# A recommender kernel: turning tile 2 earlier, looking up 8 fields instead of 10 with matmuls, and another order of the prologue

**Trace summary.** One profiled execution on the slowest core, in us unless ns is written; L12 is line 12 of the kernel. 1 busy time (PEld: TensorE's weight loads), 2 busy tenths in 40 slices (PEclk: granted clock), 3 DMA queues, 4 the chain that ended last, 5 costly groups with the idle time before them and its releaser, 6 DMA issues.

```text
span 457.9 us, 9612 instructions
## 1 busy us (share of the span) xinstructions
PE 427.5 (93%) x4208; PEld 400.4 (87%) x4208; DVE 198.7 (43%) x276; ACT 144.2 (31%) x191; POOL 230.2 (50%) x220
## 2 busy tenths in 40 slices
PE   2799899999972999999999999999999999999988
PEld 1465898899872999999999999999999999999977
DVE  0388672761303552376046804572356426433100
ACT  1553055201540133333233423323331343203211
POOL 5777787877777777787778577730000000000000
PEclk9987899999995699999999999999999999999989
DMA  7932631450016320652056203620162006300000
GB/s 247 388 133 54 165 92 26 132 151 8 8 34 193 102 63 8 175 147 65 8 133 181 72 7 91 199 67 29 52 194 65 1 15 183 115 1 1 1 1 0
DMA packets 20608, 41.31 MB, mean 90 GB/s; under 512 B 7870, under 2 KB 11493, under 8 KB 20438
## 3 DMA queue, kind: packets, MB, share of 16 engines
q1 hardware_dynamic: 13014, 37.49, 26.7%
q0 software_dynamic: 6912, 1.78, 4.0%
q10 hardware_dynamic: 640, 1.42, 0.9%
HBM read 14.31 MB, written 0.00 MB: 31 GB/s over the span
## 4 chain that ended last, share of the span: by engine, by line
PE 86%; ACT 2%; DVE 2%; SPq 1%; DMA 1%; issue 0%; ACTq 0%
PE h1t_ps L690 43%; PE top_ps L732 16%; PE gram_ps L722 8%; PE work_ps L805 3%; PE work_ps L786 3%; PE top_ps L749 3%; PE work_ps L797 2%; PE gram_ps L703 2%; PE top_ps L741 1%; PE top_ps L742 1%; SPq L253 1%; DVE prods L558 1%; DMA source_sb<-x_sb 1%; PE top_ps L756 1%; PE work_ps L710 1%; ACT thrice_sb L384 1%
## 5 line engine op out<-in xcount | busy, mean ns | idle before, releaser
L324 POOL DMA_INDIRECT rows_sb<-tbl,ids_sb x216 | 230.0, 1065 | 72.1 <-issue 65.2
L690 PE MATMUL h1t_ps<-w_sb,prods 117*128 117x128 f32 x1736 | 216.6, 280 | 12.2 <-DVE prods L558 12.0
L690 PEld LDWEIGHTS h1t_ps<-w_sb,prods 117*128 117x128 f32 x1736 | 204.2, 194 | 18.0 <-issue 8.8
L558 DVE TENSOR_TENSOR prods<-source_sb,x_sb 117x512 f32<-117x512 f32 x64 | 58.9, 953 | 63.3 <-PE h1t_ps L690 35.5
L732 PE MATMUL top_ps<-gram,w_sb 128*128 128x128 f32 x624 | 72.7, 279 | 1.4 <-ACT gram L357 1.4
L732 PEld LDWEIGHTS top_ps<-gram,w_sb 128*128 128x128 f32 x624 | 71.9, 196 | 1.5 <-ACT gram L357 1.5
L357 ACT ACTIVATE gram<-gram_ps 128x1280 f32<-128x1280 f32 x32 | 39.6, 1236 | 70.6 <-PE gram_ps L722 70.6
L558 DVE TENSOR_TENSOR prods<-source_sb 117x1024 f32<-117x1024 f32 x64 | 58.4, 953 | 0.0
L346 ACT ACTIVATE h1t_sb<-h1t_ps 128x512 f32<-128x512 f32 x31 | 18.5, 597 | 98.3 <-PE h1t_ps L690 95.3
L722 PE MATMUL gram_ps<-spread,h1t_sb 32*128 32x80 f32 x1024 | 37.2, 283 | 0.7 <-ACT h1t_sb L346 0.7
L722 PEld LDWEIGHTS gram_ps<-spread,h1t_sb 32*128 32x128 f32 x1024 | 32.3, 190 | 4.7 <-ACT h1t_sb L346 0.9
(11 more groups left out here) (73 smaller groups left out, 283.6 us busy)
## 6 DMA issues: line engine op xcount, KB each, us to landing
source_sb<-x_sb SPq DMA_DIRECT2D x154, 156.0 KB
hot_near<-hot_ids SPq DMA_DIRECT2D x6, 640.0 KB, 3.9
rows_sb<-tbl,ids_sb POOLq DMA_INDIRECT x216, 6.2
w_sb<-w SPq DMA_DIRECT2D x1, 2496.0 KB, 17.8
source_sb<-x_sb SPq DMA_DIRECT2D x22, 78.0 KB
prods<-hot_ids SPq DMA_DIRECT2D x2, 640.0 KB, 7.9
prods<-hot_ids SPq DMA_DIRECT2D x2, 512.0 KB, 9.1
hot_tab_sb<-hot_tab ACTq DMA_DIRECT2D x1, 644.0 KB, 10.9
```

Of the source, the lines that this page charges most:

```text
L324: pool.indirect_dma_start(rows_sb[t % 2][:, f, :], None, tables[f], bass.IndirectOffsetOnAxis(ap=ids_sb[:, t, f:f + 1], axis=0))\
L558: dve.tensor_tensor(to[0:ROWS, k:k + many, :], part[0:ROWS, low:low + many, :], one.to_broadcast([ROWS, many, CHUNK]), ALU.mult).then_inc( ...
L690: last = pe.matmul(h1t_ps[n % 2][:, g, :], at, w0_sb[0:rows_of(k), k, :], start=(k == 0), stop=(k == NP - 1))
```

**Timings so far.**

| what | value |
|---|---|
| median of three runs | 463.38 us (463.33 to 466.09) |
| the profiled execution's own time | 459.69 us |
| its span | 457.9 us |
| TensorE matmul, busy | 427.5 us (93%) |
| VectorE, busy | 198.7 us (43%) |
| ScalarE, busy | 144.2 us (31%) |
| GpSimd, busy | 230.2 us (50%) |

**Reference program.**

```python
e = jnp.stack([tbl_0[ids[:, 0]], ..., tbl_38[ids[:, 38]]], axis=1)        # (1024, 39, 16)
x0 = h = e
outs = []
for W in (L0_rec_W0, L0_rec_W1):                                          # 128 outputs each
    Hout, P, _ = W.shape
    Wr = W[:, :, 0].reshape(Hout, x0.shape[1], h.shape[1])
    h = jnp.einsum('bfd,bqd,hfq->bhd', x0, h, Wr)
    outs.append(h)
z = jnp.sum(jnp.concatenate(outs, axis=1), axis=2)                        # (1024, 256)
h = jnp.concatenate([z, dense_ctx], axis=1)                               # (1024, 272)
h = jnp.maximum(h @ W_top1 + b_top1, 0.0)
h = jnp.maximum(h @ W_top2 + b_top2, 0.0)
y = h @ W_top3
```

**Modification.** From tile 2 on, fields 0 to 7 instead of 0 to 9 are looked up on TensorE, in two groups instead of three, and GpSimd gathers the other 31 instead of 29. Tile 2 is tripled in chunk 0 of tile 1 and turned in the four slots of its chunk 1, as the later tiles are. In the prologue, the squares for the look-ups of tiles 0 and 1 come before all copies of the context's products on ScalarE, and TensorE runs the whole look-up of tile 0 before the context's matmuls.

```diff
--- before.py
+++ after.py
@@ -48,6 +48,8 @@
 HOT_FIRST = 18
 HOT_EARLY = 2
 HOT_GROUPS = ((0, 4), (4, 8), (8, 10))
+STEADY = 8
+STEADY_GROUPS = HOT_GROUPS[:2]
 FIRST_GROUPS = ((10, 13), (13, 16), (16, 18))
 
 
@@ -126,7 +128,7 @@
         m2_sb = sb("m2_sb", [128, M2 // 128, BT])
         y_sb = sb("y_sb", [1, BATCH])
 
-        hot_near = sb("hot_near", [128, HOT, BT])
+        hot_near = sb("hot_near", [128, STEADY, BT])
         hot_tab8_sb = sb("hot_tab8_sb", [128, HOT, D * DEEP8])
         hot_tab10_sb = sb("hot_tab10_sb", [128, HOT_FIRST - HOT, D * DEEP10 + 1])
         hot_numbers_sb = sb("hot_numbers_sb", [128, 2 + DEEP10])
@@ -217,14 +219,14 @@
 
         def hot_count(t):
 
-            return len(groups_first) * min(t + 1, HOT_EARLY) + len(HOT_GROUPS) * max(t + 1 - HOT_EARLY, 0)
+            return len(groups_first) * min(t + 1, HOT_EARLY) + len(STEADY_GROUPS) * max(t + 1 - HOT_EARLY, 0)
 
         def gathers(t):
 
-            return 16 * sum(LATE if u < SPLIT_TILES else F - HOT for u in range(t % 2, t + 1, 2))
+            return 16 * sum(LATE if u < SPLIT_TILES else F - STEADY for u in range(t % 2, t + 1, 2))
 
         def soon_gathers(t):
-            return 16 * (SOON - (HOT_FIRST if t < HOT_EARLY else HOT))
+            return 16 * (SOON - (HOT_FIRST if t < HOT_EARLY else STEADY))
 
         def hot_slots(t, c):
 
@@ -232,12 +234,7 @@
 
         def lot_slot(t, c, slot):
 
-            if t + 1 < TILES:
-                if t == 1:
-                    return {(2, 3): 0, (3, 0): 1, (3, 1): 2, (3, 2): 3}.get((c, slot))
-                if t > 1 and c == 1:
-                    return slot
-            return None
+            return slot if 1 <= t < TILES - 1 and c == 1 else None
 
         @block.sync
         def _(sp):
@@ -245,7 +242,7 @@
                 if t > HOT_EARLY:
                     sp.wait_ge(hot_brought, hot_count(t - 1))
                 sp.dma_start(hot_near[:, :, :].rearrange("p f b -> p (f b)").bitcast(i32),
-                             hot_ids[t:t + 1, 0:HOT * BT].to_broadcast([128, HOT * BT]))\
+                             hot_ids[t:t + 1, 0:STEADY * BT].to_broadcast([128, STEADY * BT]))\
                   .then_inc(hot_ids_loaded[t % 2], 16)
 
             def bring_source(t, h, j, g, shift):
@@ -333,7 +330,7 @@
             pool.wait_ge(ids_loaded, 16)
             for t in range(HOT_EARLY, TILES):
                 pool.wait_ge(rows_tripled, 2 * (t - 1))
-                for f in range(HOT, F):
+                for f in range(STEADY, F):
                     gather(t, f)
 
         @block.scalar
@@ -441,7 +438,7 @@
 
             def measure_near(t):
                 act.wait_ge(hot_ids_loaded[t % 2], 16 * (t // 2 + 1))
-                measure(hot_near, 0, HOT, 0)
+                measure(hot_near, 0, STEADY, 0)
 
             def measure_first(t):
                 act.wait_ge(hot_ids_loaded[t], 16)
@@ -458,13 +455,11 @@
             act.activation(spread[:, :, :, F:FO].rearrange("p g s o -> p g (s o)"),
                            own_sb[:, :].rearrange("p (g s) -> p g s", g=1).to_broadcast([128, CHUNKS * GROUPS, 2]),
                            ACT.Copy).then_inc(w0_ready, 1)
-            act.wait_ge(ctx_loaded, 16 * 3)
-            for m in range(M1 // 128 // 2):
-                copy_given(m)
             act.wait_ge(numbers_loaded, 16)
             for t in range(HOT_EARLY):
                 measure_first(t)
-            for m in range(M1 // 128 // 2, M1 // 128):
+            act.wait_ge(ctx_loaded, 16 * 3)
+            for m in range(M1 // 128):
                 copy_given(m)
             triple_part(0, False)
             triple_part(0, True)
@@ -497,9 +492,6 @@
                         relu_m2(t - 1)
                     elif c == 3:
                         copy_y(t - 1)
-                if t == 1 and c == 2:
-                    triple_part(t + 1, False)
-                    triple_part(t + 1, True)
                 for slot in (1, 2):
                     if lots[slot] is not None:
                         copy_lot(t + 1, lots[slot], work_ps[:, :])
@@ -513,7 +505,10 @@
                     copy_lot(t + 1, lots[3], work_ps[:, :])
                 if c == 1 and t >= 1:
                     relu_m1(t - 1)
-                if c == 0 and SPLIT_TILES <= t + 1 < TILES:
+                if c == 0 and HOT_EARLY <= t + 1 < SPLIT_TILES:
+                    triple_part(t + 1, False)
+                    triple_part(t + 1, True)
+                elif c == 0 and SPLIT_TILES <= t + 1 < TILES:
                     triple_rows(t + 1, 0)
                     triple_rows(t + 1, 1)
                 if c == 2 and t + 2 < TILES:
@@ -669,12 +664,12 @@
                 if hot_slots(t, c):
                     if t == 1:
                         dve.wait_ge(hot_pick_ready, 4 * HOT_EARLY + 1)
-                    for i in range(len(HOT_GROUPS)):
+                    for i in range(len(STEADY_GROUPS)):
                         pick8_rows(t + 1, i, hot_count(t) + i + 1, work_ps)
                 if c == 1 and t >= 1:
                     add_given(t - 1, [top_ps])
                 if c == 2 and t + 2 < TILES:
-                    near_is_one(hot_near, 0, HOT, DEEP8, 2 * HOT_EARLY + 1 + t)
+                    near_is_one(hot_near, 0, STEADY, DEEP8, 2 * HOT_EARLY + 1 + t)
             add_given(TILES - 1, last_m1_ps)
 
         @block.tensor
@@ -836,12 +831,10 @@
                               ctx_sb[:, BATCH // 2 * half:BATCH // 2 * (half + 1)], start=True, stop=True)\
                       .then_inc(given_ready, 1)
 
-            pe.wait_ge(ctx_loaded, 16 * 3)
-            for m in range(M1 // 128 // 2):
-                given(m)
             first_eight(0)
             first_ten(0)
-            for m in range(M1 // 128 // 2, M1 // 128):
+            pe.wait_ge(ctx_loaded, 16 * 3)
+            for m in range(M1 // 128):
                 given(m)
             first_eight(1)
             first_ten(1)
@@ -894,7 +887,7 @@
                 for slot in (1, 2, 3):
                     if slot > 1 and n >= 1:
                         layer1(n, slot)
-                    if hot:
+                    if hot and slot <= len(STEADY_GROUPS):
                         if slot == 1:
                             pe.wait_ge(hot_made, 2 * HOT_EARLY + t)
                             pe.wait_ge(spread_ready, n // 2 + 1)
```

**Forecast.** TensorE was taken to bound the kernel. Terms: +3.2 later turning, -16.3 hole, -2.2 look-ups, about -1.1 late triple, together -16.4 us; plus 3 us half clock gives -13.4, so 450.0 us from 463.38, range 445.0 to 456.0 us.

**Outcome.** The kernel now needs 5.4% less time.

The changed kernel takes 438.23 us (median of four runs, 436.54 to 441.16) against 463.36 us before, a ratio of 0.946 with a 95% interval of 0.940 to 0.952.

What follows compares the result with a forecast made beforehand.

Steps and rivals of the forecast that it cites:

- the hole between tiles 1 and 2: TensorE before tile 2's first products: waits and half clock worth 10.8 + 5.5 = 16.3 us, removed by turning in chunk 1.
- a new wait of 5.7 us for the gathers: Turning of tile 2: TensorE ready at 104.6 us, last gather landing at 109.4, turning starting at about 110.3.
- the later start of the turning: Turning of tile 2 in tile 1: at 110.3 instead of 107.1 us, moving the end by +3.2 us.
- Half clock behind the new wait, 3 us: After tile 2's turning: 3 us added for a stretch at half clock, with 0 to 5.5 possible.
- The prologue's gain dies in the wait for the gathers: Prologue to tile 2's turning: about 2 us quicker, all lost in the new wait for tile 2's gathers.
- Fewer look-ups, 2.2 us: Behind tile 2's turning: five later look-up groups of 0.45 us each fall away, -2.2 us.
- Later tiles hold: Tile 3: the 104th gather lands near 149 us, TensorE wants the tile near 160 us, so no wait.
- The base: Whole kernel: the 13.4 us gain was taken from 463.38 us, giving 450.0 us.

**Why the prediction was wrong in size and right in direction.**

**The main cause.** The gain comes from the hole between tiles 1 and 2. With tile 2 turned in the last chunks of tile 1, TensorE stood still for 5.72 and 5.05 us ahead of tile 2's first products, because VectorE was waiting for the copies into `source_sb`:

```profile
139.84 0.69 DVE L558 TENSOR_TENSOR prods<-source_sb,x_sb 117x512 f32<-117x512 f32 x1 [11.68 <-DMA source_sb<-x_sb]
140.68 0.77 PE L690 MATMUL h1t_ps<-w_sb,prods 117*128 117x128 f32 x2 [5.72 <-DVE prods L558]
145.21 1.23 DVE L558 TENSOR_TENSOR prods<-source_sb,x_sb 117x1024 f32<-117x1024 f32 x1 [4.68 <-DMA source_sb<-x_sb]
146.50 3.21 PE L690 MATMUL h1t_ps<-w_sb,prods 117*128 117x128 f32 x12 [5.05 <-DVE prods L558]
```

The clock was granted at 0.50, which is 1.2 of 2.4 GHz, and the matmuls in and behind the hole took 6.0 us longer than at full clock. With nothing but the turning moved to chunk 1, the kernel took 443.28 us against 459.95 us, 16.7 us less. With the turning put back alone, the changed kernel took 456.61 us instead of about 438.5 us. The prediction priced the hole at 10.8 us of waits and 5.5 us of half clock. This step was right; the terms measured 10.8 + 6.0.

**The step that failed: a new wait of 5.7 us for the gathers.** The prediction let the last gather of tile 2 start at 103.17 us, land 6.2 us later by the median of the page's DMA list, and the turning begin at 110.3 us. The gather started at 103.87 us, and ScalarE took its rows 2.46 us later. The turning began at 107.16 us after a wait of 1.1 us. TensorE itself came at 106.05 us and not at 104.6 us as predicted, which shortened the wait further but did not move the end. In a second profiled execution of the same kernel there was no wait. The distance from the start of the gather to that of the triple was 2.3 us there, 2.4 us with only the turning moved, 2.8 us with the old prologue put back and 2.4 us with eight spare gathers, whose rows nobody reads, ahead of tile 2's last six. The trace of before already spoke against 6.2 us. The 21st gather, the last of tile 0, started at 28.85 us, and the triple that needs its rows began at 33.12 us, 4.27 us later:

```profile
28.85 0.94 POOL L324 DMA_INDIRECT rows_sb<-tbl,ids_sb  x1 [0.30 <-issue]
33.12 0.68 ACT L384 ACTIVATE thrice_sb<-rows_sb 128x288 f32<-128x288 f32 x1
```

The Trainium skill, "DMA: Bandwidth & Descriptors", in "Anatomy of one DMA — SWDGE (gpsimd) path", gives a DMA that GpSimd issues a fixed cost of about 2.0 us plus its bytes at 436 GB/s. For these 8 KB that makes an estimate of 2.0 us; the measured 2.3 to 2.8 us, which are counted from the start of GpSimd's instruction, agree with it far better than the list's median. In the sum, the later start of the turning stood with 3.2 us and measured 0.1 us, so this term was 3.1 us too large.

**Half clock behind the new wait, 3 us: not paid, since the long wait was not there.** With a wait of 1.1 us the clock stayed at 1.00 from 104 to 116 us. That a long one costs clock is shown: with the eight spare gathers TensorE waited 8.3 us, the clock read 0.50 to about 122 us, and half clock cost 3.0 us. The kernel then took 451.70 us. That this is close to the 450.0 us predicted is partly luck, since the wait was 2.6 us longer than the predicted one and 1.6 us came from the end of the kernel. That a short wait never costs clock is not shown, as the next point says. The Trainium skill, "TensorE: Matmul & The Clock Gate", in "What's actually happening", has the same two states, 1.2 GHz after idleness and 2.4 GHz when busy, and the traces agree with it.

**The end of the kernel.** The last second layer of 78 matmuls took 10.60 us before, with a clock of 0.50 behind two short waits (0.69 and 1.36 us), and 8.98 us after. The prediction had no term for these 1.6 us. It is not shown that the change brought them: with only the turning moved the layer again took 10.60 us, with the old prologue put back 8.97 us, and the two waits were the same each time. What decides whether the clock falls there stays open.

**The base.** The predicted 13.4 us were reckoned in the trace and taken from the median. The trace before is of an execution at 459.69 us, under its median of 463.36 us, while the one after, at 437.83 us, is at its median of 438.23 us. So the spans differ by 21.9 us and the medians by 25.1 us. The kernel before also moves as a whole: measured again beside other kernels, its medians were 459.95 and 462.67 us. Against the spans the prediction was short by 8.5 us: 3.1 for the landing, 3.0 for the clock, 1.6 for the end, 0.5 for the hole's half clock, and 0.3 of rest.

**The prologue's gain dies in the wait for the gathers: it does die, for the most part, but mostly for another reason.** TensorE was 2.0 us ahead at the first product (42.60 against 44.64 us), as forecast. By 64 us it was only 0.6 us ahead, since the clock from 53 to 66 us read 0.87 instead of 1.00, and the wait for the gathers took the rest. The prediction had only the second reason. With the old prologue the kernel took 439.67 us against 438.51 us; these 1.2 us are inside what the runs scatter.

**Fewer look-ups, 2.2 us: right.** From the start of the turning to the end it is 332.8 us with 10 fields and 329.0 us with 8 (both with the turning moved and the old prologue); of these 3.8 us, 1.6 are the last second layer. The twelve more gathers cost nothing, since GpSimd stays ahead.

**Later tiles hold: right, and its time of landing by luck.** The last gather of tile 3, the 104th, was forecast to land near 149 us, and ScalarE took the rows at 148.87 us after a wait of 4.55 us. But that gather started at 145.54 us, 3.3 us earlier, so a later start and a shorter landing made up for each other. TensorE wanted the rows only at 155.02 us and did not wait.

**What to carry to other kernels.**

A long wait in the middle of a TensorE-bound kernel can cost its length plus the half clock behind it, here 10.8 + 6.0 us, so an early start of the copies that feed the next tile can pay more than the wait alone says. For waits of about 1 us the clock is a matter of the execution: one of 1.1 us cost none here, while behind the two of 0.69 and 1.36 us at the end it fell in four executions of eight. Before a duration from a list of medians goes into a sum, look for the same thing in the timeline: here one pair of rows (gather issued, consumer started) bounded the landing at 4.27 us where the list said 6.2, and 6.1 of the 8.5 us that the forecast was short hung on it (3.1 of landing and 3.0 of clock). Take base and difference from the same execution, or add what lies between the profiled execution and the median to the range.

**What the runs showed that was not expected.**

The rows of tile 2's last gather are there 2.3 to 2.8 us after GpSimd's instruction begins, in six profiled executions. The profile's own figure from issue to landing is no steady measure of this: its median was 6.2 us in the kernel before (5.4 to 7.4) and 4.6 to 6.4 us in the runs above. In the second execution of the changed kernel it was never under 5.5 us, although ScalarE worked on such rows 2.30 us after the gather began. What it measures was not found out.

The clock of the first 66 us differs between executions with the same instructions. The turning of tile 2 came at 107.16 and 107.75 us in two executions of the changed kernel, and the clock from 53 to 66 us read 0.87 and 0.74. From the turning on they took 328.8 and 328.9 us. What scattered between these two was thus all ahead of the turning; between other executions the last second layer adds its 1.6 us.
